# Two-word matrix products, halved output tiles and moved vector work in a six-layer transformer kernel on eight cores

**Profile.** The page is one execution under the profiler, slowest core; times in us unless marked ns, Lnnn a source line. Parts: engine busy times, 40 slices in busy tenths (PEclk is TensorE's granted clock), DMA queues, the critical chain, the costliest instruction groups (busy, mean ns, idle before and its releaser), DMA issues.

```text
span 229.1 us, 4873 instructions; the slowest of 8 cores (222.6 to 229.1 us)
## 1 busy us (share of the span) xinstructions
PE 216.7 (95%) x2065; PEld 182.4 (80%) x2065; DVE 102.6 (45%) x268; ACT 89.3 (39%) x217; POOL 18.2 (8%) x22
## 2 busy tenths in 40 slices
PE   6798998969999999999989999998999999999994
PEld 6685787846798889888878988897888888888883
DVE  3378997782524047847584433664360100000000
ACT  3034995422231743002221635765256311332130
POOL 6000063090000000000410000000000000000000
PEclk9999899987999999989999988999999998898999
DMA  6999999752301585554980296400055579989200
GB/s 120 312 318 352 258 336 348 269 175 100 94 1 53 233 318 157 200 189 150 270 312 9 64 302 216 159 0 3 0 186 183 183 255 288 257 283 282 114 0 20
DMA packets 7301, 42.19 MB, mean 184 GB/s; under 512 B 936, under 2 KB 1536, under 8 KB 2928
## 3 DMA queue, kind: packets, MB, share of 16 engines
q1 hardware_dynamic: 6992, 41.41, 55.1%
q10 hardware_dynamic: 288, 0.48, 1.0%
HBM read 41.77 MB, written 0.11 MB: 183 GB/s over the span
## 4 chain that ended last, share of the span: by engine, by line
PE 75%; DVE 10%; DMA 8%; ACT 3%; POOL 2%; SPq 1%; issue 1%; DVEq 0%
PE bank L172 67%; DMA ring<-w_wk 8%; PE bank L1049 3%; POOL prob L225 2%; PE bank L796 1%; DVE prob L526 1%; PE bank L767 1%; DVE xn L455 1%; SPq L204 1%; DVE split_lo L483 1%; PE bank L176 1%; DVE mx L525 1%; PE bank L175 1%; PE bank L174 1%; ACT split_hi L268 1%
## 5 line engine op out<-in xcount | busy, mean ns | idle before, releaser
L172 PE MATMUL bank<-xT,ring 128*64 128x112 f32 x1184 | 64.1, 270 | 2.0 <-DMA ring<-w_qk 1.8
L172 PEld LDWEIGHTS bank<-xT,ring 128*64 128x64 f32 x1184 | 60.5, 143 | 6.8 <-issue 4.4
L172 PE MATMUL bank<-ring,hT 128*112 128x256 f32 x196 | 48.7, 404 | 0.0
L172 PEld LDWEIGHTS bank<-ring,hT 128*112 128x112 f32 x196 | 35.4, 186 | 9.6 <-issue 0.7
L433 ACT ACTIVATE hT<-bank,cb_sb 128x112 f32<-128x112 f32 x64 | 17.1, 366 | 31.6 <-PE bank L172 31.6
L753 DVE SCALAR_TENSOR_TENSOR X<-bank,share,X 112x256 f32<-112x256 f32 x8 | 3.9, 484 | 51.0 <-PE bank L172 51.0
L796 PE MATMUL bank<-ident 128*128 128x128 f32 x92 | 13.6, 307 | 1.6 <-POOL ident L216 1.6
L796 PEld LDWEIGHTS bank<-ident 128*128 128x128 f32 x92 | 13.0, 220 | 1.8 <-POOL ident L216 1.6
L697 DVE CUSTOM_DVE_ANT_0 p<-bank,mask_sb 112x375 f32<-112x375 f32 x16 | 8.7, 546 | 8.4 <-PE bank L172 8.1
L174 PE MATMUL bank<-split_hi,cTs_hi 128*125 128x512 f32 x24 | 11.1, 464 | 0.3 <-DVE split_lo L483 0.3
L172 PE MATMUL bank<-ring,oT 128*112 128x256 f32 x48 | 11.3, 386 | 0.0
(11 more groups left out here) (193 smaller groups left out, 282.5 us busy)
## 6 DMA issues: line engine op xcount, KB each, us to landing
ring<-w_e SPq DMA_DIRECT2D x16, 1024.0 KB, 7.2
ring<-w_gu SPq DMA_DIRECT2D x4, 1024.0 KB, 6.5
ring<-w_f SPq DMA_DIRECT2D x3, 1024.0 KB, 6.5
ring<-w_wq SPq DMA_DIRECT2D x2, 1024.0 KB, 13.5
ring<-w_w SPq DMA_DIRECT2D x2, 1024.0 KB, 18.8
ring<-w_dn SPq DMA_DIRECT2D x4, 512.0 KB, 4.5
ring<-w_qk SPq DMA_DIRECT2D x2, 512.0 KB, 8.0
ring<-w_qk SPq DMA_DIRECT2D x1, 1024.0 KB, 11.8
```

The source lines that it names most:

```text
L172: return nc.tensor.matmul(o, left, right, start=start, stop=stop)
```

**Timings so far.**

| what | value |
|---|---|
| three runs | 228.24, 255.88, 240.20 us (median 240.2) |
| profiled execution: its span on the slowest core | 229.1 us |
| spans of the eight cores in it | 222.6 to 229.1 us |
| granted TensorE clock, cores 0 to 3 and 4 to 7 (medians) | 0.971 and 0.949 |
| TensorE busy | 216.7 us, 95% |
| VectorE, ScalarE, GpSimd busy | 102.6, 89.3, 18.2 us |
| weights and inputs read | 41.8 MB, 183 GB/s over the span |

**Computes.**

```python
x = x + _L0_attn_ref(_layernorm(x))            # 16 heads of 64, softmax
x = x + _L0_xattn_ref(_layernorm(x), ctx)      # wq, wk, wv, l2-normed q and k, no softmax, wo; then an MLP w1, gelu, w2
x = x + _L0_ffn_ref(_layernorm(x))             # 16 experts (top 4) and 2 shared ones, silu(gate) * up, down
x = x + _L1_attn_ref(_layernorm(x))            # linear attention: 16 heads of 16, rms-normed q and v, causal sum
x = x + _L1_xattn_ref(_layernorm(x), ctx, mask)  # 16 heads over one shared k, v; softmax of sim + mask; plus a gated MLP
x = x + _L1_ffn_ref(_layernorm(x))             # 8 experts, every one computed, the top 2 kept:
    h = gelu(einsum('bsd,edf->bsef', x, W1) + b1)     # d = 256, f = 1024
    all_out = einsum('bsef,efd->bsed', h, W2) + b2
```

**Patch.** It does these things:

- The down products of the last layer, the query product and the output product of the second layer take two float32r words of each operand, with three products in place of one float32 product. ScalarE writes the high words; VectorE writes the rest for the last layer, GpSimd for the second layer's two weights.
- Products with tokens as output rows (w2, the first experts' down, wo1) are issued as two halves, tokens 0 to 63 and 64 to 111. The first layer's mixing writes only the half of the rows that each head owns.
- The two split weights of the context are split in halves of 1,024 columns; the low words of the context move to GpSimd, the scaling of its keys from GpSimd to VectorE.
- The fourth layer computes scores on four row groups of 32, and the mixed values by features; the queries' lengths are applied at its end.
- In the fifth layer GpSimd divides each head's probabilities by their sum ahead of the turn, with six buffers, and scores run four heads ahead; the spreading of reciprocals by TensorE is gone.
- Three more weight chunks of the last layer have a place outside the ring, and its chunks are placed by a list.
- Residuals of the first MLP are added to its bank while the normalization runs.

The diff, cut to its core:

```diff
-SLOT, SLOTS, LANES = 1024, 13, 12
+SLOT, SLOTS, LATE, LANES = 1024, 13, 6, 12
+LAST_PLACES = [SLOTS, SLOTS + 2, SLOTS + 4, 8, 10, 0, 2, 4, 6]
...
-                pool.wait_ge(s("k_lengths"), 1)
-                for m in range(CH):
-                    view = kn[:, m, :].rearrange("p (h d) -> p h d", d=DH)
-                    nc.gpsimd.tensor_tensor(view, view, kss[:, m, :].unsqueeze(2).to_broadcast([CP, H, DH]), ALU.mult).then_inc(s("k_norm"), 1)
...
+                def x_w_lo(name):
+                    for half in range(2):
+                        pool.wait_ge(s(f"x_{name}_hi"), half + 1)
+                        hi, lo = x_pair(name, half * INNER, INNER)
+                        nc.gpsimd.tensor_tensor(lo, w(name, half * INNER, INNER), hi.bitcast(F32), ALU.subtract).then_inc(s(f"x_{name}_lo"), 1)
+                x_w_lo("wq")
+                x_w_lo("xwo")
...
+                    pool.wait_ge(s("e_recip"), h // 2 + 1 if h < H - 1 else H // 2 + 1)
+                    nc.gpsimd.tensor_tensor(p1[:, h % P1S], p1[:, h % P1S], rs[:, h:h + 1].to_broadcast([T, S2]), ALU.mult).then_inc(s("e_norm"), 1)
...
-                def split_hi(name):
-                    n = SPLIT.index(name)
-                    cols = dict(CHUNKS)[name]
+                def split_hi(name, half):
                     act.wait_ge(*loaded(name))
-                    A(pair(name, 0, cols)[0], w(name, 0, cols), ACT.Copy).then_inc(s("split_hi"), 1)
+                    A(pair(name, half * INNER, INNER)[0], w(name, half * INNER, INNER), ACT.Copy).then_inc(s("split_hi"), 1)
...
+                def f_w_hi(e, first=0, last=FT):
+                    if first == 0:
+                        act.wait_ge(*loaded(f"e2_{e}"))
+                        if e >= 2:
+                            act.wait_ge(s("f_y"), e - 1)
+                    for f in range(first, last, 2):
+                        A(words(e, f, 2)[:, :, 0, :], w(f"e2_{e}", f * D, 2 * D).rearrange("p (f d) -> p f d", d=D), ACT.Copy).then_inc(s("f_w_hi"), 1)
...
+                            act.wait_ge(s("f_hid"), 2 * e + f // 4 + 1)
+                            A(hh[:, e % 2, f - 3:f + 1, :], hT[:, e % 2, f - 3:f + 1, :], ACT.Copy).then_inc(s("f_h_hi"), 1)
...
+                    for half in range(2):
+                        hi, lo = pair(name, half * INNER, INNER)
+                        dve.wait_ge(s("split_hi"), 2 * SPLIT.index(name) + half + 1)
+                        V.tensor_tensor(lo, w(name, half * INNER, INNER), hi.bitcast(F32), ALU.subtract).then_inc(s("split_lo"), 1)
...
+                dve.wait_ge(s("ctx_kept"), 6)
+                dve.wait_ge(s("k_lengths"), 1)
+                for m in range(CH):
+                    view = kn[:, m, :].rearrange("p (h d) -> p h d", d=DH)
+                    V.tensor_tensor(view, view, kss[:, m, :].unsqueeze(2).to_broadcast([CP, H, DH]), ALU.mult).then_inc(s("k_norm"), 1)
...
+                def f_w_lo(e):
+                    for f in range(0, FT, 2):
+                        dve.wait_ge(s("f_w_hi"), 4 * e + f // 2 + 1)
+                        both = words(e, f, 2)
+                        ins = V.tensor_tensor(both[:, :, 1, :], w(f"e2_{e}", f * D, 2 * D).rearrange("p (f d) -> p f d", d=D), both[:, :, 0, :].bitcast(F32), ALU.subtract)
+                    ins.then_inc(s("f_w_lo"), 1)
+                def f_h_lo(e):
+                    for n in range(2):
+                        dve.wait_ge(s("f_h_hi"), 2 * e + n + 1)
+                        part = slice(4 * n, 4 * n + 4)
+                        V.tensor_tensor(hl[:, e % 2, part, :], hT[:, e % 2, part, :], hh[:, e % 2, part, :].bitcast(F32), ALU.subtract).then_inc(s("f_h_lo"), 1)
...
+                def on_halves(bank, col, left, right, start, stop):
+                    for part in (slice(0, DH), slice(DH, T)):
+                        ins = mm(ps[bank][part, col:col + D], left[:, part], right, start, stop)
+                    return ins
...
-                        ins = mm(ps[g][:, 2 * j * T:2 * (j + 1) * T].rearrange("p (h i) -> p h i", h=2), vA[:, tile(2 * g + j)],
-                                 probT[:, g, 2 * j:2 * j + 2, :], True, True)
+                        for half in range(2):
+                            h = 2 * (2 * g + j) + half
+                            ins = mm(ps[g][half * DH:(half + 1) * DH, j * T:(j + 1) * T], vA[:, h * DH:(h + 1) * DH], probT[:, g, 2 * j + half, :], True, True)
...
-                        ins = mm(ps[1 + n][0:T, :], xT[:, k, :], w("wq", k * INNER + 512 * n, 512), k == 0, k == KT - 1)
+                            pe.wait_ge(s("x_xT_lo"), k + 1)
+                            pe.wait_ge(s("x_wq_lo"), k + 1)
+                        ins = mm(ps[1 + n][0:T, :], cut(xTw, slice(None), k), x_pair("wq", k * INNER + 512 * n, 512), k == 0, k == KT - 1)
...
-                    pe.wait_ge(s(("x_o_kept_a", "x_o_kept_d")[n]), 1)
-                    ins = by_tokens(ps[1][0:T, 0:D], oT, "xwo", tiles=range(4 * n, 4 * n + 4))
+                    pe.wait_ge(s("x_o_hi"), n + 1)
+                    pe.wait_ge(s("x_xwo_lo"), n + 1)
+                    for f in range(4 * n, 4 * n + 4):
+                        for part in range(2):
+                            mm(ps[1][0:T, 0:D], oTw[0][:, f, :], x_pair("xwo", f * D, D)[part], f + part == 0, False)
+                for n in range(2):
+                    pe.wait_ge(s("x_o_lo"), n + 1)
+                    for f in range(4 * n, 4 * n + 4):
+                        ins = mm(ps[1][0:T, 0:D], oTw[1][:, f, :], x_pair("xwo", f * D, D)[0], False, f == FT - 1)
...
-                    ins = by_tokens(ps[6][0:T, 0:D], hT[:, 0], "w2", False, True, range(4 * n, 4 * n + 4))
+                    ins = by_tokens_on_halves(6, hT[:, 0], "w2", False, True, range(4 * n, 4 * n + 4))
...
-                        at = ps[1][0:T, 0:D] if summed else ps[6 + pair % 2][0:T, (e % 2) * D:(e % 2 + 1) * D]
-                        ins = mm(at, hT[:, g % 2, e, :], w(f"dn{g}", e * D, D), not summed or e == 0, not summed or e == 1)
+                        bank, col = (1, 0) if summed else (6 + pair % 2, e % 2 * D)
+                        ins = on_halves(bank, col, hT[:, g % 2, e, :], w(f"dn{g}", e * D, D), not summed or e == 0, not summed or e == 1)
...
-                        ins = mm(ps[D_BANKS[g]][0:T, h * T:(h + 1) * T], qz[:, g // 2, 4 * (g % 2) + h, :], qT[:, g // 2, :], True, True)
-                    ins = mm(ps[3][0:T, h * 16:(h + 1) * 16], prob[:, h // 4, h % 4, :], qsq[:, 768 + h * 16:768 + (h + 1) * 16], False, h == H - 1)
...
+                for k in range(KT):
+                    for r in range(4):
+                        part = slice(32 * r, 32 * r + 32)
+                        ins = mm(ps[D_BANKS[r]][0:T, 2 * k * T:2 * (k + 1) * T].rearrange("p (e i) -> p e i", e=2), xT[part, k, :], qm[part, k, :, :], True, True)
...
+                    for k, e, r in itertools.product(range(KT), range(2), two):
+                        ins = mm(ps[2][32 * r:32 * r + 32, (2 + k) * T:(3 + k) * T], vpad[:, 8 * k + 2 * r + e, :], prob[:, r, 2 * k + e, :], e == 0, e == 1)
...
+                for k in range(KT):
+                    ins = mm(ps[3][0:T, tile(k)], oTn[:, k, :], ident[:, :], False, k == KT - 1)
...
-                def e_spread(n):
-                    pe.wait_ge(s("e_recip"), n + 1)
-                    if n:
-                        pe.wait_ge(s("e_rb"), n)
-                    for j in range(8):
-                        h, half = 8 * n + j, j % 2
-                        ins = mm(ps[7][half * DH:(half + 1) * DH, (j // 2) * T:(j // 2 + 1) * T], rs[:, h:h + 1].to_broadcast([T, DH]), ident[0:T, 0:T], True, True)
-                    ins.then_inc(s("e_spread"), 1)
...
-                    pe.wait_ge(s("e_exp"), h + 1)
+                    pe.wait_ge(s("e_norm"), h + 1)
...
-                    pe.wait_ge(s("f_hid"), 2 * e + 2)
+                    pe.wait_ge(s("f_w_lo"), e + 1)
                     if e >= 2:
                         pe.wait_ge(s("f_y_used"), e - 1)
-                    by_tokens(ps[6 + e % 2][0:T, 0:D], hT[:, e % 2], f"e2_{e}").then_inc(s("f_y"), 1)
+                    at = ps[6 + e % 2]
+                    for f in range(FT):
+                        if f % 4 == 0:
+                            pe.wait_ge(s("f_h_lo"), 2 * e + f // 4 + 1)
+                        both = words(e, f, 1)[:, 0, :, :]
+                        if e < E1 - 1:
+                            nc.tensor.matmul(at[0:T, :].rearrange("p (w d) -> p w d", w=2), hh[:, e % 2, f, :], both, start=f == 0, stop=False)
+                            ins = nc.tensor.matmul(at[0:T, D:2 * D], hl[:, e % 2, f, :], both[:, 0, :], start=False, stop=f == FT - 1)
+                        else:
+                            for n in range(2):
+                                nc.tensor.matmul(at[0:T, 0:D], hh[:, e % 2, f, :], both[:, n, :], start=f + n == 0, stop=False)
```

(153 more changed lines are left out.)

299 lines of the change are left out of this document (157 added, 142 removed).

**Outcome.** New time over old: 0.9056, so faster.

The changed kernel takes 206.36 us (median of 4 runs, 206.07 to 218.67); the kernel before took 241.18 us beside it (median of 4, 228.24 to 255.88). The granted TensorE clock varied between executions of both, and the comparison leaves disturbed ones out: the ratio of the rest is 0.9056, with a 95% interval of 0.9007 to 0.9106, so 228.24 us became some 206.7 us. The two profiled executions span 229.1 and 204.5 us.

A forecast was written before the change was run, and what follows sets the result against it. TensorE was taken to bound the kernel almost everywhere, busy 216.7 of 229.1 us. Terms of 8.5 + 2 + 2.5 + 1 + 1.5 + 3.5 + 3 + 2 = 24 us gave 205 us; with 2 us given back, 207 us, range 200 to 219.

The forecast's parts named there:

- faster: Whole kernel: faster by over 2%, chance 0.93; within 2% had 0.04, slower by over 2% had 0.03.
- 2 us given back for a lower clock: Whole kernel: 2 us taken off the summed gain for a lower granted clock and new collisions with GpSimd.
- The last layer, 8.5 us: Last layer's down products: a tile falls from 0.53 to 0.37 us in float32r, saving 8.5 us after small stalls.
- The second layer's products, 2 us: Second layer's query and output products: by the same measure as the last layer's down products, they save 2 us.
- The keys' scaling, 2.5 us: Second layer's first norm: moving the keys' scaling off GpSimd, beside which VectorE's scalings last 1.54 and 1.87 us, saves about 2.5 us.
- The start, 1 + 1.5 us: Start: splitting in halves begins the 2.29 us split about 1 us earlier; mixing by half tiles saves 1.5 us.
- The fourth layer, 3.5 us: Fourth layer's scores and mixing, 3.37 + 3.23 us: row and column groups and an earlier keys' product save 3.5 us.
- The fifth layer, 3 us: Fifth layer: the spreading and its waits, such as a 0.54 us eviction, go, saving 3 us.
- The feared hold-up by GpSimd: Fifth layer, part of the 234 us case: GpSimd's sixteen scalings hold VectorE up as at the second layer's norm.
- Halved tiles and early residuals, 2 us: Elsewhere in the kernel: halved tiles and residuals added early give 2 us.
- The other side, 234 us: ScalarE and VectorE fall behind TensorE in the last layer, GpSimd delays VectorE in the fifth: 234 us; slower by over 2%, 0.03.

**Why the prediction was right in its time, and where its sum was not.**

**The main cause.** The kernel was and is bounded by TensorE, and the change took 16.3 us of work out of 220.8 us at full clock. The largest part is the last layer, 4.9 us: a down product of eight tiles took 3.64 us in float32 and takes 2.97 us in two float32r words. With these products alone changed, the kernel before went from 220.3 to 220.8 us to 215.9 us a core at full clock. The second layer gave 4.0 us, the fourth 2.7, the fifth 2.6, the start 1.3 or more. The rest of the measured 22 us (228.24 us times 1 - 0.9056) is clock, as the two dies of the kernel before ran with 0.95 and 0.97 in its profiled execution and those of the changed one with 1.00. That part can't be put down to the change: in another session the changed kernel ran at 0.91 to 0.95, below the one before, and the medians were 218.07 and 233.59 us, 6.6% less in place of 9.4%.

**The time, 207 us.** 206.36 us were measured, inside 200 to 219, and "faster" was right. The number was luck, two errors that met: a sum of 24 us of work where there were 16.3 (16.8 by the means of cores), and 2 us given back for a lower clock where 8.3 us of clock came in (profiled executions). In the other session the same kernel took 218.07 us, close to the upper end of the range.

**The last layer, 8.5 us: the step that failed.** The prediction took a float32 tile as 0.53 us, from a product of 4.2 us over which that core's granted clock was 0.87 (it was 1.00 for the up product right before), and set it against 0.23 us for 512 columns and an estimate of 0.14 us for 256, both at full clock. The tile of two words was right (0.23 + 0.12 us), but the float32 tile is 0.455 us at full clock (3.64 us for eight on a core at 1.00). The term is then 0.67 x 8 = 5.4 us less small stalls, and 4.9 us were measured. At a clock of 0.81 the same edit saves 1.04 us an expert, 8.3 us in all (8.5 us by the whole stage), so the size was one of a slowed core. That the stage lost 8.3 us between the two profiled executions (64.5 and 56.2 us) bears the 8.5 us out only in appearance: 3.4 us of it is clock.

**The second layer's products, 2 us.** 1.3 us: with both put back to float32 the stage took 20.6 us at full clock in place of 19.35. The Trainium skill ("FP8 and Floating Point Precision", section TensorE Precision Notes) says that true float32 takes four passes through the array. The rows agree: 256 columns take 0.455 us in float32 and 0.12 us in float32r. Three products for one thus leave about three quarters of the time, and no more.

**The keys' scaling, 2.5 us.** Right: moved alone it gave 2.7 us in its stage, and the two scalings fell from 1.54 and 1.87 us to 0.29 and 0.34 us. The Trainium skill ("SBUF — State Buffer", section Who interferes with whom) says that VectorE's two-port modes, which `tensor_scalar` can enter, and GpSimd take one shared port pair for a whole instruction, and the other blocks. The rows agree: the second and third of GpSimd's three instructions on the keys, of 1.88 us each, ended at 49.5 and 51.4 us, and VectorE's two scalings at 49.6 and 51.5. So does a scaling of 1.53 us under GpSimd's weight split, 0.41 us before.

**The start, 1 + 1.5 us** (splitting in halves, mixing by half tiles). Not refuted. One core of each kernel gives 1.3 us for both, but the start differs from core to core at full clock: 45.4 to 48.1 us on 11 cores with the old start (mean 46.4), 42.7 to 45.2 us on 16 with the new one (mean 43.6), over six profiled executions. Those means are 2.8 us apart. What spreads the cores, and what each of the two terms gave, was not tried.

**The fourth layer, 3.5 us.** 2.7 us, by the stage; no run isolated it. The scores and mixing products lost 4.2 us, but 2.0 us now pass between them, where the chain goes through VectorE's masks and lengths.

**The fifth layer, 3 us.** 2.6 us by the stage, at like clock; no run isolated it. The feared hold-up by GpSimd did not come: VectorE's shifts last 547 ns beside it and 546 ns without it.

**Halved tiles and early residuals, 2 us.** 0.9 us for the first MLP and the third layer, by making the 26 tiles whole again. Halving gives 0.033 us a tile, where 2 us over all 34 halved tiles would need 0.06 us, and no gain of the early residuals shows: with whole tiles the first MLP took 10.03 us, before the change 9.95.

**The other side, 234 us** (ScalarE and VectorE fall behind with the splitting). They did not. In the last layer the chain of waits is TensorE up to the last sum.

**What to carry to other kernels.**

Before a duration goes into a sum, read the granted clock of its stretch, and take both sides of a difference at one clock: the same edit was worth 5 us at full clock and 8 us at 0.81. In a run on eight cores, pair cores by clock and compare their spans; that gives the work, and what remains is the clock of that execution and may not come again. Better still, time one stage on a core whose clock was full over that stage: such times repeat far more closely than spans do. Work handed to GpSimd can stretch VectorE's instructions beside it; ask which they are, and which of them the chain needs.

**What the runs showed of the hardware.**

- The clock steps from 1.00 to a level of 0.81 and can stay there: in the changed kernel with its halved tiles made whole, core 4 had 1.00 up to 120 us, TensorE busy without a gap from 115 us on, and 0.81 from then to 217 us. This is neither of the two levels, 1.2 and 2.4 GHz. The Trainium skill ("TensorE: Matmul & The Clock Gate", section Seeing it yourself) describes a limiter that takes a die of four cores to 13/16, 1.95 GHz; the level agrees. That it takes a whole die does not: in one execution of the kernel before with only the last layer in two words, cores 0, 1, 4 and 5 had 1.00 over the last layer and cores 2, 3, 6 and 7 had 0.81, one pair of each die.
- The sessions differed with the same code. The kernel before had core clocks of 0.94 to 0.99 in its first profiled execution, mostly 0.89 to 0.92 in the second session and 0.92 to 0.98 in the third, which was on another chip than the second.
- Beside GpSimd, scalings from SBUF to SBUF lasted 1.5 to 1.9 us in place of 0.3 to 0.4 us, while shifts with a bank as one input kept their 0.55 us. The two differ in the operation too, so where VectorE reads is not shown to be the reason.
- At full clock a stage repeats closely from core to core and from session to session: the changed kernel's third layer took 26.41 to 26.44 us on the 16 cores of two sessions. Only the start spreads, by 1.4 us within one execution and up to 2.9 us within others.
